# A four-tap convolution: four products, or one product and three vector additions, in a two-layer macaron block

## The diff under test

Wx is used as it is, and TensorE does one product for the convolution instead of four. ScalarE's copy out of the bank multiplies by the last tap's factor and adds the bias; VectorE then adds the three earlier taps, each as a shifted read of the bank times a factor by partition, with a wait between them. The four weight matrices, the instructions that made them and the padding of the tokens go. The lists of all five engines are ordered anew, in all layers; below stand the beginnings of VectorE's list and parts of GpSimd's, and the others are left out. (The new order takes it that signals are held back by runs of indirect transfers.)

```diff
@@ -100,7 +100,6 @@
         rows = sb("rows", [P, NROWS])
         consts = sb("consts", [P, NCONST])
         w_sq = sb("w_sq", [P, 5, P])
-        w_conv = sb("w_conv", [P, TAPS, P])
         w_gu = sb("w_gu", [P, 2, HID])
         w_dn = sb("w_dn", [P, HJ, P])
         a_sq = sb("a_sq", [P, 5, P])
@@ -146,7 +145,7 @@
         ss = sb("ss", [P, UNITS, TILES])
         tt = two("tt", [P, TILES, P])
         tu = two("tu", [P, TILES, P])
-        xp = two("xp", [P, SEQS, PAD + S])
+        xp = two("xp", [P, GROUP])
         xc = two("xc", [P, SEQS, S])
         bufA = two("bufA", [P, GROUP])
         bufB = two("bufB", [P, GROUP])
...
@@ -502,21 +499,32 @@
             act.wait_ge(s_ttr, n(u))
             if u >= 2:
                 act.wait_ge(s_y, n(u) - 2)
-            act.activation(xp[u % 2][:, :, PAD:], seqs(bank[u % 2][:, :]), ACT.Copy).then_inc(s_tx, 1)
+            act.activation(xp[u % 2][:, :], bank[u % 2][:, :], ACT.Copy).then_inc(s_tx, 1)
 
         def f_xb_tensor(pe, u):
             if u == 0:
-                pe.wait_ge(s_const, 2)
+                pe.wait_ge(s_act_const, 3)
             pe.wait_ge(s_tx, n(u))
-            for k in range(TAPS):
-                m = pe.matmul(bank[u % 2][:, :], w_conv[:, k, :], xp[u % 2][:, :, k:k + S], start=(k == 0), stop=(k == PAD))
-            m.then_inc(s_xb, 1)
+            pe.matmul(bank[u % 2][:, :], w_sq[:, 0, :], xp[u % 2][:, :], start=True, stop=True).then_inc(s_xb, 1)
 
         def f_xc_scalar(act, u):
             act.wait_ge(s_xb, n(u))
             if u >= 2:
                 act.wait_ge(s_ix, n(u) - 2)
-            act.activation(xc[u % 2][:, :, :], seqs(bank[u % 2][:, :]), ACT.Identity, bias=cols[:, CB:CB + 1]).then_inc(s_conv, 1)
+            act.activation(xc[u % 2][:, :, :], seqs(bank[u % 2][:, :]), ACT.Identity, scale=cols[:, CW0 + PAD:CW0 + TAPS],
+                           bias=cols[:, CB:CB + 1]).then_inc(s_tap, 1)
+
+        def f_conv_vector(dve, u):
+
+            xb, to = seqs(bank[u % 2][:, :]), xc[u % 2]
+            dve.wait_ge(s_tap, n(u))
+            for k in range(PAD):
+                late = PAD - k
+                m = dve.scalar_tensor_tensor(out=to[:, :, late:], in0=xb[:, :, 0:S - late], scalar=cols[:, CW0 + k:CW0 + k + 1],
+                                             in1=to[:, :, late:], op0=ALU.mult, op1=ALU.add)
+                if k < PAD - 1:
+                    dve_step(dve, m)
+            m.then_inc(s_conv, 1)
 
         def f_ga_tensor(pe, u):
             pe.wait_ge(s_conv, n(u))
@@ -540,7 +548,7 @@
 
         def f_y_tensor(pe, u):
             pe.wait_ge(s_si, n(u))
-            pe.matmul(bank[u % 2][:, :], w_sq[:, 1, :], xp[u % 2][:, :, PAD:], start=True, stop=True).then_inc(s_y, 1)
+            pe.matmul(bank[u % 2][:, :], w_sq[:, 1, :], xp[u % 2][:, :], start=True, stop=True).then_inc(s_y, 1)
 
         def f_yb_scalar(act, u):
             act.wait_ge(s_y, n(u))
@@ -550,7 +558,7 @@
 
         def f_exp_scalar(act, u):
             if u == 0:
-                act.wait_ge(s_const, 3)
+                act.wait_ge(s_const, 2)
             act.wait_ge(s_sa, n(u))
             act.activation(bufA[u % 2][:, :], bufA[u % 2][:, :], ACT.Exp, scale=decay[:, 0:1], bias=decay[:, 0:1]).then_inc(s_a, 1)
 
@@ -1383,8 +1391,6 @@
         def k_copies_scalar(act):
             act.activation(ident_bf[:, :], ident, ACT.Copy)
             act.activation(half_qb[:, :], rows[:, R_QB:R_QB + P], ACT.Copy, scale=0.5)
-            for k in range(TAPS):
-                act.activation(cw_diag[:, k, :], ident, ACT.Copy, scale=cols[:, CW0 + k:CW0 + k + 1])
             act.activation(before_bf[:, :], consts[:, K_BEFORE:K_BEFORE + P], ACT.Copy)
             act.activation(half_cols[:, :], cols[:, :], ACT.Copy, scale=0.5).then_inc(s_act_const, 1)
 
@@ -1400,17 +1406,6 @@
         def k_masks_scalar(act):
             act.activation(masks[:, :], masks_wide, ACT.Copy)
             act.activation(w_gu[:, :, :], w_gu[:, :, :], ACT.Copy, scale=cols[:, N2W:N2W + 1]).then_inc(s_act_const, 1)
-
-        def k_taps_tensor(pe):
-            pe.wait_ge(s_act_const, 1)
-            pe.wait_ge(s_pool_const, 2)
-            pe.matmul(bank[E_BANKS[0]][:, :], ones, cw_diag.rearrange("p k d -> p (k d)"), start=True, stop=True).then_inc(s_cw, 1)
-
-        def k_weights_vector(dve):
-            dve.wait_ge(s_act_const, 3)
-            dve.wait_ge(s_cw, 1)
-            dve.tensor_tensor(w_conv[:, :, :], w_sq[:, 0:1, :].to_broadcast([P, TAPS, P]),
-                              bank[E_BANKS[0]][:, :].rearrange("p (k d) -> p k d", k=TAPS), ALU.mult).then_inc(s_const, 1)
 
         def k_decay_vector(dve):
             dve.wait_ge(s_act_const, 2)
@@ -1472,14 +1467,12 @@
             pool.memset(tout[:, :, :], 0.0).then_inc(s_pool_const, 1)
             for h in range(2):
                 pool.memset(carry[h][:, E_ROUTED:E_ALL], float(E_ROUTED * REGION))
-                pool.memset(xp[h][:, :, 0:PAD], 0.0)
                 pool.memset(at[h][:, :], 0.0)
                 pool.memset(chosen[h][:, TILES, :], 0.0)
             pool.memset(ones24[:, :, :], 1.0)
             for k in range(1, MOST_PARTS + 1):
                 pool.memset(over[:, (k - 1) * E_ROUTED:k * E_ROUTED - 1], 1.0)
                 pool.memset(over[:, k * E_ROUTED - 1:k * E_ROUTED], 1.0 if k == MOST_PARTS else 1.0 - E_ROUTED)
-            pool.memset(ones, 1.0)
             pool.memset(ones_bf[:, :], 1.0).then_inc(s_pool_const, 1)
             pool.wait_ge(s_pool_const, 2)
             pool.wait_ge(s_first, 16 * FIRST)
...
@@ -1721,358 +1716,362 @@
 
         @block.vector
         def _(dve):
+            q_limits_vector(dve, 0, 0)
+            q_limits_vector(dve, 1, 0)
+            q_stats_vector(dve, 1, 0)
             q_stats_vector(dve, 0, 0)
-            q_limits_vector(dve, 0, 0)
             q_mom1_vector(dve, 0)
-            q_stats_vector(dve, 1, 0)
-            k_first_vector(dve)
-            r_start_vector(dve, 0)
-            q_limits_vector(dve, 1, 0)
             q_mom1_vector(dve, 1)
             q_par1_vector(dve, 0)
             q_scale_vector(dve, 0, 0)
-            q_whole_vector(dve, 0, 0)
+            k_first_vector(dve)
             q_par1_vector(dve, 1)
             q_scale_vector(dve, 1, 0)
+            q_whole_vector(dve, 0, 0)
             q_whole_vector(dve, 1, 0)
+            q_stats_vector(dve, 4, 0)
+            q_stats_vector(dve, 2, 0)
+            q_stats_vector(dve, 5, 0)
             q_out_vector(dve, 0, 0)
-            q_stats_vector(dve, 2, 0)
+            q_limits_vector(dve, 4, 0)
+            q_limits_vector(dve, 3, 0)
+            q_out_vector(dve, 1, 0)
+            f_stats_vector(dve, 0)
+            f_stats_vector(dve, 1)
+            k_decay_vector(dve)
+            f_mom_vector(dve, 0)
+            q_limits_vector(dve, 2, 0)
             q_stats_vector(dve, 3, 0)
-            f_stats_vector(dve, 0)
-            q_out_vector(dve, 1, 0)
-            f_stats_vector(dve, 1)
-            f_mom_vector(dve, 0)
-            q_limits_vector(dve, 3, 0)
-            q_limits_vector(dve, 2, 0)
             q_mom_vector(dve, 1, 0)
-            q_stats_vector(dve, 4, 0)
-            k_weights_vector(dve)
-            k_decay_vector(dve)
+            q_limits_vector(dve, 5, 0)
+            q_mom_vector(dve, 2, 0)
             q_par_vector(dve, 1, 0)
             q_scale_vector(dve, 2, 0)
+            q_scale_vector(dve, 3, 0)
             q_whole_vector(dve, 2, 0)
-            q_limits_vector(dve, 5, 0)
-            q_scale_vector(dve, 3, 0)
-            q_stats_vector(dve, 5, 0)
-            q_limits_vector(dve, 4, 0)
-            q_mom_vector(dve, 2, 0)
+            f_conv_vector(dve, 0)
+            f_conv_vector(dve, 1)
             q_out_vector(dve, 2, 0)
             q_whole_vector(dve, 3, 0)
-            f_stats_vector(dve, 2)
-            f_left_vector(dve, 0)
             q_par_vector(dve, 2, 0)
             q_scale_vector(dve, 4, 0)
...
@@ -2308,70 +2312,69 @@
         @block.gpsimd
         def _(pool):
             k_first_gpsimd(pool)
-            k_split_gpsimd(pool)
             q_root1_gpsimd(pool, 0)
             q_root1_gpsimd(pool, 1)
             q_bias_gpsimd(pool, 0, 0)
+            k_split_gpsimd(pool)
             q_bias_gpsimd(pool, 1, 0)
             f_root_gpsimd(pool, 0)
             q_root_gpsimd(pool, 1, 0)
+            q_root_gpsimd(pool, 2, 0)
             q_bias_gpsimd(pool, 2, 0)
             q_bias_gpsimd(pool, 3, 0)
-            q_root_gpsimd(pool, 2, 0)
+            q_bias_gpsimd(pool, 4, 0)
             f_rstd_gpsimd(pool, 0)
             f_b_gpsimd(pool, 0)
             f_root_gpsimd(pool, 1)
             f_b_gpsimd(pool, 1)
-            q_bias_gpsimd(pool, 4, 0)
             f_root2_gpsimd(pool, 0)
+            f_rstd_gpsimd(pool, 1)
             q_root_gpsimd(pool, 3, 0)
...
             q_root_gpsimd(pool, 1, 1)
+            f_root2_gpsimd(pool, 5)
+            f_xh_gpsimd(pool, 4)
+            f_xh_gpsimd(pool, 5)
```

(222 more changed lines are left out.)

2050 lines of the change are left out of this document (990 added, 1060 removed).

## The computation

```python
def causal_depthwise_conv(x, conv_w, conv_b):
    B, S, D = x.shape
    xp = jnp.pad(x, ((0, 0), (K - 1, 0), (0, 0)))
    out = conv_b
    for k in range(K):                       # K = 4
        out = out + conv_w[k] * xp[:, k:k + S, :]
    return out
...
t = rmsnorm(x, norm1_w)
xb = jnp.einsum('bsd,de->bse', t, Wx)
xb = causal_depthwise_conv(xb, conv_w, conv_b)
h = rg_lru(xb, Wi, Wa, lam)                  # gates sigmoid(xb @ Wa), sigmoid(xb @ Wi), then a scan
yb = jax.nn.gelu(jnp.einsum('bsd,de->bse', t, Wy))
mix = jnp.einsum('bsd,de->bse', h * yb, Wo)
```

## Where the time went without the edit

| | before |
|---|---|
| time, median of 3 runs | 687.74 us (686.81 to 688.09) |
| profiled execution: time; span | 685.73 us; 683.9 us |
| mean granted TensorE clock | 0.981 |
| TensorE (PE) busy | 613.3 us, 90% |
| weight loads (PEld) busy | 481.4 us, 70% |
| VectorE (DVE) busy | 495.5 us, 72% |
| ScalarE (ACT) busy | 387.9 us, 57% |
| GpSimd (POOL) busy | 389.5 us, 57% |

### Profiler output for the unedited kernel

How to read it: one execution, slowest core, us unless ns; L and a number is a source line. 1 busy time by engine, 2 the same in 40 slices (tenths; PEclk the granted TensorE clock), 3 DMA queues, 4 the chain that set the end, 5 groups by cost and what they waited for, 6 DMA issues and landing times. The chain is left out here.

```text
span 683.9 us, 14455 instructions
## 1 busy us (share of the span) xinstructions
PE 613.3 (90%) x4174; PEld 481.4 (70%) x4174; DVE 495.5 (72%) x1730; ACT 387.9 (57%) x1023; POOL 389.5 (57%) x416
## 2 busy tenths in 40 slices
PE   2378999999999999999988999998999999978982
PEld 1235565656666788887887786777878998767972
DVE  6989788698999976646235799989768775563336
ACT  2578858789776455553454836554475355534441
POOL 4334645355667857777752704752564765777543
PEclk9998999999999999999999999999999999999997
DMA  7999000000042346677767410215205545666897
GB/s 258 410 409 388 4 0 1 1 0 17 31 115 58 112 131 188 175 206 202 228 202 232 155 59 1 74 37 147 68 33 150 161 119 163 195 190 187 232 312 257
DMA packets 60125, 100.97 MB, mean 148 GB/s; under 512 B 10288, under 2 KB 28592, under 8 KB 59792
## 3 DMA queue, kind: packets, MB, share of 16 engines
q1 hardware_dynamic: 50832, 81.52, 39.0%
q0 software_dynamic: 8640, 17.84, 7.3%
q10 hardware_dynamic: 576, 0.69, 0.3%
HBM read 61.79 MB, written 38.23 MB: 146 GB/s over the span
## 5 line engine op out<-in xcount | busy, mean ns | idle before, releaser
L832 POOL DMA_INDIRECT rows_by_expert<-xx,sidx x128 | 126.8, 990 | 81.0 <-DVE xx L811 45.5
L1075 PE MATMUL bank<-tint,twt 128*128 128x128 f32 x1136 | 150.5, 281 | 6.6 <-DVE thidt L1113 5.8
L1075 PEld LDWEIGHTS bank<-tint,twt 128*128 128x128 f32 x1136 | 138.9, 195 | 18.8 <-DVE thidt L1113 11.1
L1113 DVE TENSOR_TENSOR thidt<-tsil,bank 128x256 f32<-128x256 f32 x142 | 58.1, 418 | 91.4 <-ACT tsil L1091 76.7
L1124 POOL DMA_INDIRECT rows_done<-tout,tin x98 | 95.8, 978 | 46.8 <-issue 24.4
L1091 ACT ACTIVATE tsil<-bank 128x256 f32<-128x256 f32 x142 | 53.1, 386 | 85.8 <-PE bank L1075 85.4
L1050 PE MATMUL bank<-e_dn,thidt 128*128 x568 | 89.5, 284 | 10.8 <-ACT tint L1084 4.0
L1050 PEld LDWEIGHTS bank<-e_dn,thidt 128*128 128x128 f32 x568 | 76.4, 193 | 25.5 <-issue 25.1
L1099 ACT ACTIVATE tout<-bank,tin 128x128 f32<-128x128 f32 x142 | 50.3, 368 | 48.6 <-PE bank L1056 41.8
L1124 POOL DMA_INDIRECT rows_done<-tout,tdst x44 | 44.1, 1001 | 30.9 <-ACT tout L1099 16.0
L1288 PEld LDWEIGHTS bank<-bufA,bufB 128*127 128x127 f32 (+6 forms) x448 | 47.6, 176 | 11.4 <-issue 5.6
(11 more groups left out here) (277 smaller groups left out, 1324.1 us busy)
## 6 DMA issues: line engine op xcount, KB each, us to landing
twt<-moe_gu SPq DMA_DIRECT2D x142, 256.0 KB
rows_by_expert<-tout SPq DMA_DIRECT2D x25, 715.0 KB, 20.0
tin<-rows_by_expert SPq DMA_DIRECT2D x142, 65.0 KB
hid<-rows_done SPq DMA_DIRECT2D x12, 512.0 KB, 5.8
x<-x_in SPq DMA_DIRECT2D x8, 256.0 KB, 4.6
rows_by_expert<-xx,sidx POOLq DMA_INDIRECT x128
out<-x SPq DMA_DIRECT2D x8, 256.0 KB
rows_done<-tout,tin POOLq DMA_INDIRECT x98, 3.2
```

The lines of the kernel that those rows point to most:

```text
L832: pool.indirect_dma_start(out=rows_by_expert, out_offset=bass.IndirectOffsetOnAxis(ap=sidx[h][:, k:k + 1], axis=0), in_=xx[h][:, r, t, :], ...
L1075: m = pe.matmul(bank[UP_BANKS[p][j]][:, c * P:(c + 1) * P], weights[:, c * P:(c + 1) * P], tint[g % TURNS][:, :], start=True, stop=True)
L1113: dve.tensor_tensor(thidt[g % TURNS][:, :, :].rearrange("p j c -> p (j c)"), tsil[g % TURNS][:, :], bank[UP_BANKS[p][j]][:, INNER:2 * INNE ...
```

## Expected

TensorE was taken to bound the kernel between 40 and 240 us, with VectorE taking over after the change. Gains of 5 us there and 4 us behind: 687.7 - 9 = 678.7, call it 679 us, 8 times in 10 between 667 and 692.

## On the chip

Change in run time: +4.3%.

The kernel after takes 714.88 us (median of 9 runs, 713.05 to 718.56) where the kernel before took 686.17 us beside it: a ratio of 1.0426, 95% interval 1.0404 to 1.0447. It is slower by some 29 us. The profiled execution took 716.3 us, its span is 714.5 us, and the mean granted TensorE clock is 0.974.

What follows compares the result with a forecast made beforehand.

Steps and rivals of the forecast that it cites:

- The exchange between the engines: Convolution, nearly all within 40 to 240 us: TensorE loses about 23.6 us of products, VectorE gains about 16.4 us of additions.
- the two sums for its stretch: Between 40 and 240 us: TensorE's work falls to about 168 us, VectorE's rises to about 191 and becomes the limit.
- What the exchange is worth: Between 40 and 240 us: a gain counted as 5 us, the additions being a dependent chain before the gates.
- The bound of 9 us on the gain: Between 40 and 240 us: at most some 9 of 200 us left if VectorE could be packed without gaps.
- the term for the new order: Behind 240 us: 4 us gained from expert tiles drawn into TensorE's freed time and from the new order, together.
- The way to the other side that the prediction named: Last units' routing: fuller VectorE starts scatters and expert tiles about 16 us later, half paid back; about 695 us; slower 0.21.

## Afterwards

### Why the prediction was wrong

The prediction was 679 us, faster by 9; measured is 715 us, slower by 29.

**The exchange between the engines was sized nearly rightly, the two sums for its stretch less so.** The prediction expected 23.6 us less on TensorE and 16.4 us more on VectorE. Measured: the product's records fill 10.6 us instead of 31.5, so 20.9 less, and the 24 additions take 17.8 us, 744 ns each instead of the 682 ns taken from another instruction of that shape. From 40 to 240 us it reckoned with 168 us of work for TensorE and 191 for VectorE, which would be the limit; busy times of 178.9 and 183.0 us were measured. VectorE was the fuller engine up to 120 us (38.1 and 38.7 of 40 us, against 30.3 and 38.2), but from 120 to 160 us TensorE was, with 39.4 against 38.6 us.

**What the exchange is worth was put at 5 us in the stretch where it acts; it depends on the order.** The kernel after was 3.9 us ahead of the kernel before when the sixth of the eight units ended the recurrent layer (182.5 against 186.4 us), and 6.5 us behind when the eighth did (231.6 against 225.1). With the new convolution set into the old order the kernel took 711.2 us, 3.7% more than before: TensorE's next product in the list waited 14.5 us for the additions between 40 and 90 us, and the engine's granted clock was 0.70 there against 0.93. In the new order, which was made for it, the new convolution is a gain: with the four products put back and the new order kept, the kernel took 731.2 us, 16 us more than with the one product. The bound of 9 us on the gain, reckoned from the slack of VectorE in the old order, was therefore no bound in the new one.

**The step that failed is the term for the new order, booked as a small gain inside 4 us.** The prediction counted 4 us of gain behind 240 us, from expert tiles drawn forward and from the new order together. Measured there is a loss. The order is the main cause of the outcome: keeping the new convolution and the new order up to about 245 us, and putting the old order back behind it, takes the kernel from 715 to 692.3 us. These 22 of the 29 us are lost where no convolution runs. The rest, 1.06% of the time before or about 7 us, is what the new convolution and the new order cost together in front, and there no price of one alone can be given. Where the first recurrent layer ends, the kernel before stands at 225.1 us. Starting from it, the new order alone loses 24 us (249.4) and the new convolution then wins 18 back (231.6); or the new convolution alone loses 23 us (248.5) and the new order wins 17 back. Behind that point the order costs much the same with either convolution: with the four products in place the new order takes 21.8 us more there than the old one. So this loss does not come from the additions running late.

**The way to the other side that the prediction named was the wrong one.** It let VectorE's additions delay the routing by 16 us and came to 695 us. The first layers end 6.5 us late, not 16, and the larger part of the loss does not start there.

**How the order costs it.** An engine works through its list in the order that it has. TensorE stood idle for 3.83 us at 198 us, before the counts of a routing step, while a down product that was ready stood behind them; moved in front of them in another run, it ran from 198.04 us on. The Trainium skill ("Perfetto Trace Analysis", Sequencer Loop) says that a sequencer reads the next instruction and pushes an engine instruction into a queue, and that this instruction then waits for its semaphores and for resources. The trace agrees, in those 3.83 us: the counts waited for VectorE's choice of experts. In the new lists such waits are many and small: behind 245 us TensorE is without work for 57.5 us, with the old lists for 42, and its instructions fill another 8.5 us more. It waited 20 times for VectorE's hidden values of the expert tiles, 14.5 us in all, against 11 times and 9.6 us with the old lists. But these waits are no sum of separate costs. With the wait of 3.83 us filled and one of 2.7 us cut to 0.83, the kernel took 713.7 us, within the spread of the kernel after. What was won showed up as a loss further on: a granted clock of about half stood from 206 to 212 us instead of from 199 to 206 us, and the stage behind the second wait waited 5.46 us where it had waited 2.55.

**What stays open** is which choice of the new order is to blame. Of the 24 us that the kernel after loses behind the recurrent layer, the traces put 21.4 behind the end of the first unit's attention (409.6 us before, 418.8 after). With the old order put back only from about 425 us on, the kernel took 700.2 us, 14 us less than the kernel after. GpSimd's new list alone, set among the old lists, took the kernel from 692.3 to 730.5 us, so one list that does not fit the others can cost more than all five new ones together; about 13 of these 38 us come at a wait that the mixing itself made. The opposite exchange, the kernel after with one old list, was not tried. Whether signals are held back by runs of indirect transfers, as the new order takes it, no run here tested.

### What to carry to other kernels

A new order of fixed lists is a change of its own, with a price that can have the other sign: here it cost 22 us where none of the exchanged work runs, and none of that can be read from the busy times before. When a diff both moves work and orders lists anew, forecast the two apart, and give the second a wide range on both sides; to judge it on the chip, keep the new work and put the old order back in part, with the seam where each engine has done the same set of stages in both orders, and look in the trace for what the seam itself costs (about 4 us at one of the two seams here). A single wait filled in one list may only lengthen the next wait of its partner: count a mend from where the chain ends, not from the wait that it removed.

### What the runs showed of the hardware

One comparison in the routing step (128x256, VectorE) took 424 ns as its shortest and 425 ns as its median, and 1.50 us once, at 199.53 us, where an addition on GpSimd ran from 199.48 to 200.74 us. VectorE's timeline, then GpSimd's, of the kernel after:

```profile
199.53 1.50 DVE L771 TENSOR_TENSOR above<-probs 128x256 f32<-128x256 f32 x1
```

```profile
199.48 1.26 POOL L425 TENSOR_TENSOR x<-x,half_qb 128x512 f32<-128x512 f32 x1 [0.68 <-DVE qt L417]
```

The Trainium skill ("SBUF — State Buffer", SBUF: two separate sides) has a pair of ports that VectorE or GpSimd, whichever starts first, holds for a whole instruction, and says that it bears on VectorE's instructions with two inputs in SBUF, against a GpSimd instruction that reads SBUF. Both instructions here are of that kind. The trace agrees for this one: the start fell 0.05 us behind GpSimd's, and the end 0.29 us behind GpSimd's end. The kernel before has the like at 200.42 us (1.44 us), so it explains nothing of the difference.

TensorE's granted clock was lower where it had less work: 0.70 on the mean between 40 and 90 us, a value between its two levels, in the kernel with the additions in the old order (33.4 of 50 us busy), and 0.93 there in the kernel before (44.5 of 50 us busy). Of the first kernel, the first gate's product between 40 and 90 us, and then between 120 and 160 us, where the granted clock was 1.00:

```profile
L531 PE MATMUL bank<-xc,w_sq 128*128 128x512 f32 x8 | 8.3, 1140 | 14.5 <-DVE xc L523 14.5
```

```profile
L531 PE MATMUL bank<-xc,w_sq 128*128 128x512 f32 x4 | 2.1, 619 | 1.9 <-DVE xc L523 1.9
```

The same product takes 1140 ns in the one stretch and 619 ns in the other. A wait in a list can thus be paid twice, in idle time and in slower products behind it. Behind 245 us the granted clock shows no such difference (0.98 in the kernel after and with the old order there): of the 24 us between those two spans 15.5 are idle time, and why TensorE's instructions fill the other 8.5 was not settled.
